# Adjacency steps of 512 columns in three slots, for a hyperbolic graph layer

**Trace summary.** How to read it: one execution, slowest core, us unless ns; L and a number is a source line. 1 busy time by engine, 2 the same in 40 slices (tenths; PEclk the granted TensorE clock), 3 DMA queues, 4 the chain that set the end, 5 groups by cost and what they waited for, 6 DMA issues and landing times.

```text
span 943.0 us, 10206 instructions
## 1 busy us (share of the span) xinstructions
PE 887.1 (94%) x3096; PEld 548.1 (58%) x3096; DVE 781.2 (83%) x1408; ACT 396.7 (42%) x694; POOL 730.6 (77%) x646
## 2 busy tenths in 40 slices
PE   7789999999999999999999999988999999998970
PEld 7645456666666656666666566645665655665640
DVE  4997976698889889888898889866888887988976
ACT  7841534344335443444335433334334443354432
POOL 7560699887988889888987888777887878889740
PEclk9999999999999999999999999998999999998995
DMA  9999999999999999999999999999999999999500
GB/s 204 231 316 305 315 304 307 322 331 337 326 323 325 353 332 330 318 350 338 325 336 318 346 328 324 299 307 294 314 322 321 342 324 313 330 325 322 161 23 22
DMA packets 283909, 282.02 MB, mean 299 GB/s; under 512 B 9936, under 2 KB 281936, under 8 KB 283856
## 3 DMA queue, kind: packets, MB, share of 16 engines
q1 hardware_dynamic: 147056, 140.99, 52.9%
q10 hardware_dynamic: 133920, 132.53, 47.7%
q0 software_dynamic: 2880, 7.87, 2.8%
HBM read 277.15 MB, written 4.19 MB: 298 GB/s over the span
## 4 chain that ended last, share of the span: by engine, by line
PE 78%; DVE 8%; ACT 5%; ACTq 4%; issue 3%; POOL 1%; DMA 0%; SPq 0%; DVEq 0%
PE psum L909 44%; PE psum L922 10%; PE psum L921 10%; PE psum L923 10%; ACTq L278 4%; DVE a_in L370 2%; PE psum L969 2%; ACT L L697 1%; POOL a_low L829 1%; PE psum L970 1%; ACT L L665 1%; ACT a_high L634 1%; ACT u_squared L669 1%; ACT y L657 1%; PE psum L957 0%
## 5 line engine op out<-in xcount | busy, mean ns | idle before, releaser
L829 POOL TENSOR_TENSOR a_low<-a_in,a_high 128x512 fp32r<-128x512 f32 x472 | 588.9, 1281 | 121.3 <-ACT a_high L634 121.0
L370 DVE STREAM_TRANSPOSE a_in<-a_in 128x2048 f32<-128x2048 f32 x256 | 575.0, 2288 | 90.2 <-DMA a_in<-adj 88.9
L909 PE MATMUL psum<-a_in,L 128*128 128x512 f32 x1104 | 520.1, 599 | 0.0
L634 ACT ACTIVATE a_high<-a_in 128x1024 fp32r<-128x1024 f32 x236 | 246.8, 1056 | 462.0 <-issue 194.8
L909 PEld LDWEIGHTS psum<-a_in,L 128*128 128x128 f32 x1104 | 209.3, 191 | 169.2 <-issue 149.6
L921 PE MATMUL psum<-a_high,L_high 128*128 128x512 f32 x472 | 280.2, 594 | 2.9 <-POOL a_low L829 2.8
L922 PE MATMUL psum<-a_low,L_high 128*128 128x512 f32 x472 | 187.9, 398 | 0.0
L923 PE MATMUL psum<-a_high,L_low 128*128 128x512 f32 x472 | 185.9, 394 | 0.0
L921 PEld LDWEIGHTS psum<-a_high,L_high 128*128 128x128 f32 x472 | 89.7, 190 | 74.0 <-issue 62.8
L922 PEld LDWEIGHTS psum<-a_low,L_high 128*128 128x128 f32 x472 | 89.4, 189 | 66.6 <-issue 55.6
L923 PEld LDWEIGHTS psum<-a_high,L_low 128*128 128x128 f32 x472 | 88.6, 188 | 21.0
(11 more groups left out here) (196 smaller groups left out, 523.8 us busy)
## 6 DMA issues: line engine op xcount, KB each, us to landing
a_in<-adj SPq DMA_DIRECT2D x260, 512.0 KB, 10.7
a_in<-adj ACTq DMA_DIRECT2D x252, 512.0 KB, 12.9
x_rows<-x POOLq DMA_DIRECT2D x32, 128.0 KB, 6.6
x_all<-x SPq DMA_DIRECT2D x28, 128.0 KB, 4.3
out<-y POOLq DMA_DIRECT2D x28, 128.0 KB, 5.7
x_all<-x SPq DMA_DIRECT2D x6, 64.0 KB, 2.4
out<-y SPq DMA_DIRECT2D x6, 64.0 KB, 1.8
x_all<-x ACTq DMA_DIRECT2D x2, 64.0 KB, 2.3
```

Of the source, the lines that this page charges most:

```text
L370: v.transpose(unit, unit).then_inc(unit_turned, 1)
L634: a.activation(a_high[:, h % HIGH_SLOTS, :, :].rearrange("p i (g r) -> p g i r", r=R), a_in[slot][:, :, columns_of(at)].rearrange("p g (i ...
L829: last = g_e.tensor_tensor(a_low[slot][:, :, columns], a_in[slot][:, :, columns], rounded.bitcast(F32), ALU.subtract)
L909: last = t_e.matmul(bank, L[:, UNIT_TILES * w + i, :], a_in[slot][:, :, at + R * i:at + R * (i + 1)], start=begins and i == (SPLIT_TILES i ...
```

**Timings so far.**

- time, median of 3: 942.66 us (930.91 to 945.93)
- profiled execution: time, span: 945.2 us, 943.0 us
- mean granted TensorE clock: 0.976 of full speed
- busy: PE, VectorE, GpSimd, ScalarE: 94%, 83%, 77%, 42%
- packets of the DMA queues: 283,909, nearly all of 1 KB, 282.02 MB
- `a_in<-adj` issues: 260 on SyncE, 252 on ScalarE, 512 KB each
- from issue to landing, median: 10.7 us (SyncE), 12.9 us (ScalarE)
- one transposition of a unit (L370): 2273 ns, 256 of them
- in the chain: four fp32 instructions of L909 (two tiles): 1.72 us
- in the chain: one fp32r matmul of L921, L922 or L923: 0.23 us
- in the chain: scaling of the last rows on ScalarE (L731): 1.65 us

**Computes.**

```python
h = h_add(h_mul(x, embed), embed_bias)
neigh = exp_map_zero(adj @ log_map_zero(h))          # 268 MB of adjacency, read once
out = h_mul(concatenate((x, neigh), axis=1), layer)
out = h_add(out, layer_bias)
x = layernorm(x + out)
```

**Patch.** A step is 512 columns a quadrant, so a packet is 2048 bytes and a step four units; there are three slots of 32 KB, and the first pair's blocks take turns every four units. Rows of two neighbouring pairs now interleave (`h`), and the tile numbers of `x`, `y` and the output follow. Splitting begins at unit 24. The reciprocal square root takes one step of a higher order and one of Newton's in place of three of Newton's. VectorE scales the last rows, table loads of ScalarE are asked for ahead by activations of a column that is not used, and some places in the tables move.

```diff
 GROUPS = ROWS // R
-STEP_COLS = 256
+STEP_COLS = 512
 UNIT_TILES = 4
 UNIT_COLS = UNIT_TILES * R
 PERIOD = 16
-STEPS = PERIOD // 2
+STEP_UNITS = STEP_COLS // UNIT_COLS
+STEPS = PERIOD // STEP_UNITS
...
 V_TILES = 2 * BLOCK_TILES
+
+STEP_TILES = STEP_COLS // R
...
-IN_SLOTS = 6
+IN_SLOTS = 3
...
-SPLIT_FROM = 20
...
-X_SLOTS = (IN_SLOTS - 2, IN_SLOTS)
+X_SLOT = IN_SLOTS - 1
...
-FILLED_BY_SP = 2
+FILLED_BY_SP = 1
...
-FIRST_EVEN, EVEN_PE, EVEN_ACT = 30, 17, 16
+FIRST_EVEN, EVEN_PE, EVEN_ACT = 30, 19, 16
...
-PAIR_PE = dict(project=1)
-PAIR_ACT = dict(lift=0, v_tanh=4, squares=9, log=14, tanh=19,
+PAIR_PE = dict(project=3)
...
-PAIR_DVE = dict(sums=6, y=11, log_argument=16, m_norm=21, coefs=26, residual=AHEAD + 1, variance=AHEAD + 2,
+PAIR_DVE = dict(sums=7, y=11, log_argument=16, m_norm=21, coefs=26, residual=AHEAD + 1, variance=AHEAD + 2,
...
-LAST_ACT = dict(v_tanh=20, squares=23, log=26, tanh=28)
-LAST_DVE = dict(sums=22, y=25, log_argument=28, m_norm=30, coefs=31, residual=31, variance=31, shift=31)
+LAST_ACT = dict(v_tanh=20, squares=23, log=25, tanh=27)
+LAST_DVE = dict(sums=22, y=25, log_argument=28, m_norm=29, coefs=30, residual=31, variance=31, shift=31)
...
-    adj_v = adj.rearrange("(f g j r) (k q c) -> f j k q r g c", g=GROUPS, j=2, r=R, q=QUADS, c=STEP_COLS)
-    x_v = x.rearrange("(f q i r) d -> f q r i d", q=QUADS, i=V_TILES, r=R)
-    out_v = out.rearrange("(f q i r) d -> f q r i d", q=QUADS, i=V_TILES, r=R)
...
+    adj_v = adj.rearrange("(e g j h r) (k q c) -> e h j k q r g c", g=GROUPS, j=2, h=2, r=R, q=QUADS, c=STEP_COLS)
+    x_v = x.rearrange("(e q i r) d -> e q r i d", q=QUADS, i=STEP_TILES, r=R)
+    out_v = out.rearrange("(e q i r) d -> e q r i d", q=QUADS, i=STEP_TILES, r=R)
...
-                step = n // 2
-                return step % 2, 2 * (step // 2) + n % 2
+                step = n // STEP_UNITS
+                return step % 2, STEP_UNITS * (step // 2) + n % STEP_UNITS
...
-            return PAIR_UNITS - 2 if b == 0 else PERIOD * (b + 1)
+            return PAIR_UNITS - STEP_UNITS if b == 0 else PERIOD * (b + 1)
...
-            first, step = V_TILES * (b // 2) + b % 2, 3 - blocks
-            return range(first, V_TILES * (b // 2 + 1), step)
+            ends = STEP_TILES * (b // 4 + 1)
+            return range(ends - STEP_TILES + b // 2 % 2 + 2 * (b % 2), ends, 6 - 2 * blocks)
+
+        def place_of(tile):
+
+            return tile % STEP_TILES // 2
...
-                    if m == 0 and s == X_SLOTS[0]:
+                    if m == 0 and s == X_SLOT:
                         sp.wait_ge(x_turned, PERIOD)
                         sp.wait_ge(x_squared, PERIOD)
-                    wait(sp, unit_multiplied, PAIR_UNITS * m + 2 * (s - IN_SLOTS) + 2)
+                    wait(sp, unit_multiplied, PAIR_UNITS * m + STEP_UNITS * (s - IN_SLOTS + 1))
                     load_adj(sp, m, s, range(QUADS) if m == 0 and s < FILLED_BY_SP else QUADS_OF_SP)
...
-                guess = N.rsq[:, 0:n]
-                v.tensor_scalar(half, clamped, -0.5, None, ALU.mult)
+                guess, z = N.rsq[:, 0:n], N.arg_rec[:, 0:n]
                 step(v.tensor_scalar(guess.bitcast(I32), clamped.bitcast(I32), -0.5, ROOT_GUESS, ALU.mult, ALU.add))
-                for i in range(3):
-                    step(v.tensor_tensor(t, half, guess, ALU.mult))
-                    step(v.tensor_tensor(t, t, guess, ALU.mult))
-                    made = guess if i < 2 or rsq is None else rsq
-                    last = v.scalar_tensor_tensor(out=made, in0=t, scalar=1.5, in1=guess, op0=ALU.add, op1=ALU.mult)
-                    if i < 2:
-                        step(last)
-                return last
+                step(v.tensor_tensor(t, clamped, guess, ALU.mult))
+                v.tensor_tensor(z, t, guess, ALU.mult)
+                step(v.tensor_tensor(half, t, guess, ALU.mult))
+                step(v.scalar_tensor_tensor(out=t, in0=half, scalar=-10.0 / 3.0, in1=z, op0=ALU.add, op1=ALU.mult))
+                v.tensor_scalar(half, clamped, -27.0 / 1024.0, None, ALU.mult)
+                step(v.scalar_tensor_tensor(out=guess, in0=t, scalar=5.0, in1=guess, op0=ALU.add, op1=ALU.mult))
+                step(v.tensor_tensor(t, half, guess, ALU.mult))
+                step(v.tensor_tensor(t, t, guess, ALU.mult))
+                return v.scalar_tensor_tensor(out=guess if rsq is None else rsq, in0=t, scalar=0.5625, in1=guess,
+                                              op0=ALU.add, op1=ALU.mult)
...
+                    if c == PAIRS:
+                        dve.wait_ge(s["shift_made"], c + 1)
+                        for i, t in enumerate(tiles):
+                            last = v.tensor_scalar(y[:, t, :], y[:, t, :], N.scale[:, i:i + 1], N.shift[:, i:i + 1],
+                                                   ALU.mult, ALU.add)
+                        last.then_inc(out_made, 1)
...
-                g = u // 2 - 1 + IN_SLOTS
-                if u % 2 == 0 and IN_SLOTS <= g < PAIRS * PAIR_STEPS:
+                g = u // STEP_UNITS - 1 + IN_SLOTS
+                if u % STEP_UNITS == 0 and IN_SLOTS <= g < PAIRS * PAIR_STEPS:
                     act.wait_ge(unit_multiplied, u)
                     load_adj(act, *divmod(g, PAIR_STEPS), QUADS_OF_ACT)
...
+            prepared = itertools.count()
+
+            def prepare(function):
+
+                n = next(prepared)
+                a.activation(unused[:, n:n + 1], ones[:, :], function)
...
-                    tuple((f"store_{i}", lambda i=i: scale(i)) for i in range(n // STORED))
+                    tuple((f"store_{i}", lambda i=i: scale(i)) for i in range(n // STORED) if c < PAIRS)
...
-                run(((12, take_first_log), (13, take_first_tanh)), g)
+                run(((11, lambda: prepare(ACT.Ln)), (12, take_first_log), (12, lambda: prepare(ACT.Tanh)),
+                     (13, take_first_tanh), (13, lambda: prepare(ACT.Ln))), g)
...
-            load_adj(act, 0, FILLED_BY_SP + 1, QUADS_OF_ACT)
...
-            load_adj(act, 0, X_SLOTS[0], QUADS_OF_ACT)
+            load_adj(act, 0, X_SLOT, QUADS_OF_ACT)
             first = [(w - 4, lambda w=w: scale_L(w)) for w in range(4, PART_UNITS)]
-            first.append((1, lambda: load_adj(act, 0, X_SLOTS[0] + 1, QUADS_OF_ACT)))
             first += [(g - PX_AHEAD + 1, lambda g=g: take_px(g)) for g in range(PX_AHEAD, PERIOD)]
...
-            first += [(HIGH_L_AT + i if kept_whole(w) else HIGH_L_AT + 1 + i // 2, lambda w=w: high_L(w))
+            first += [(HIGH_L_AT + i if kept_whole(w) else HIGH_L_AT + 3 + i // 2, lambda w=w: high_L(w))
```

More of the change, by code:

```diff
@@ L38 @@
 PX_AHEAD = 9
-IN_SLOTS = 6
+IN_SLOTS = 3
 SPLIT_TILES = 2
-SPLIT_FROM = 20
+SPLIT_FROM = 24
 HIGH_SLOTS = 4
@@ L63 @@
 AHEAD = 2 * PERIOD
-FIRST_EVEN, EVEN_PE, EVEN_ACT = 30, 17, 16
+FIRST_EVEN, EVEN_PE, EVEN_ACT = 30, 19, 16
 STORED = 2
-PAIR_PE = dict(project=1)
-PAIR_ACT = dict(lift=0, v_tanh=4, squares=9, log=14, tanh=19,
+PAIR_PE = dict(project=3)
+PAIR_ACT = dict(lift=0, v_tanh=6, squares=9, log=14, tanh=19,
                 store_0=AHEAD + 5, store_1=AHEAD + 6, store_2=AHEAD + 7, store_3=AHEAD + 8)
-PAIR_DVE = dict(sums=6, y=11, log_argument=16, m_norm=21, coefs=26, residual=AHEAD + 1, variance=AHEAD + 2,
+PAIR_DVE = dict(sums=7, y=11, log_argument=16, m_norm=21, coefs=26, residual=AHEAD + 1, variance=AHEAD + 2,
                 shift=AHEAD + 3)
 PAIR_POOL = dict(rest=26)
-SHORT_ACT = dict(lift=0, v_tanh=4, squares=7, log=10, tanh=13, store_0=21, store_1=22, store_2=23, store_3=24)
-SHORT_DVE = dict(sums=6, y=9, log_argument=12, m_norm=15, coefs=18, residual=21, variance=22, shift=23)
+SHORT_ACT = dict(lift=0, v_tanh=5, squares=7, log=10, tanh=13, store_0=21, store_1=22, store_2=23, store_3=24)
+SHORT_DVE = dict(sums=7, y=9, log_argument=12, m_norm=15, coefs=18, residual=21, variance=22, shift=23)
 SHORT_POOL = dict(rest=19)
-LAST_ACT = dict(v_tanh=20, squares=23, log=26, tanh=28)
-LAST_DVE = dict(sums=22, y=25, log_argument=28, m_norm=30, coefs=31, residual=31, variance=31, shift=31)
+LAST_ACT = dict(v_tanh=20, squares=23, log=25, tanh=27)
+LAST_DVE = dict(sums=22, y=25, log_argument=28, m_norm=29, coefs=30, residual=31, variance=31, shift=31)
 LOAD_X, STORE, LAST_X, SHORT_STORE = 8, 14, 26, 30
@@ L90, in __init__ @@
          self.y_sq) = self.views(far, n, (2,) + 10 * (1,))
+        self.arg_rec = far[:, 2 * n:4 * n]
         self.n = n
@@ L113, in graph_layer @@
     PAIRS = BLOCKS // 2
-    assert D == P and N // QUADS // UNIT_COLS == PERIOD and STEP_COLS == 2 * UNIT_COLS and BLOCKS % 2 == 0
-    adj_v = adj.rearrange("(f g j r) (k q c) -> f j k q r g c", g=GROUPS, j=2, r=R, q=QUADS, c=STEP_COLS)
-    x_v = x.rearrange("(f q i r) d -> f q r i d", q=QUADS, i=V_TILES, r=R)
-    out_v = out.rearrange("(f q i r) d -> f q r i d", q=QUADS, i=V_TILES, r=R)
+    assert D == P and N // QUADS // UNIT_COLS == PERIOD and STEP_TILES == 2 * V_TILES and BLOCKS % 2 == 0
```

(31 more changed lines are left out.)

**After the run.** New time over old: 1.100, so slower.

The changed kernel takes 1031.13 us (median; 1027.84 to 1054.69), the kernel before in the same comparison 938.08 us: ratio 1.100, 95% interval 1.091 to 1.109. It is 93 us slower. Ratios and intervals leave out executions over 1.5% longer than the fastest of their kernel, as the one of 1054.69 us.

What follows compares the result with a forecast made beforehand. TensorE was taken to set the pace at 51.6 us a block, with losses only from late transfers or issues. Gains of 15 us and about 1 us of cost gave 943 - 15 + 1, about 928 us, 910 to 948 eight times in ten.

Steps and rivals of the forecast that it cites:

- a gain of 15 us with 1 us of cost: Whole run: late landings 7, start issues 3, root and last rows 3, table loads 2 us; fewer split units cost 1.3.
- The queues move 5 to 10% more: Adjacency transfers: half the packets and issues for the same bytes raises the rate, removing most late landings: 7 us.
- TensorE keeps its 51.6 us a block: Between about 75 and 900 us TensorE sets the pace; the change leaves its 51.6 us a block as it is.
- some 10 us of loss: TensorE's stage before the change: sixteen blocks are 826 us, the run needs about 835, so only some 10 us is loss.
- The slack of 5 us: Adjacency slots: estimated slack between landing, transposition, split and use falls from about 14 to 5 us.
- a slot asked for 25.8 us before its use: Adjacency slots: this lead was the argument against each slot landing too late; a load takes 12.5 us at 337 GB/s.
- The way to be slower that was named: Adjacency slots: each lands just too late, 1 us in 64 slots, 990 us; slower by over 2% had chance 0.10.
- The small terms: Start and tail: four issues instead of six 3 us, early table loads 2 us, shorter root and VectorE scaling 3 us.
- the 5: Start: ScalarE issues four transfers instead of six before the first matmul, 3 us; table loads asked for early, 2 us.
- the 3 forecast for root and scaling: Tail: square root two dependent steps shorter, last rows scaled on VectorE where ScalarE took 1.65 us: 3 us.

**Why the prediction was wrong.**

The forecast was 928 us (910 to 948), a gain of 15 us with 1 us of cost (943 - 15 + 1 is 929); measured were 1031 us, and slower by over 2% had been given a chance of one in ten.

**The main cause.** The adjacency comes through two queues, SyncE's into partitions 0 to 63 and ScalarE's into 64 to 127, and reaches the full rate (335 GB/s in the mean) only while both queues have work, each for its half. Two queues on the same half moved 212 GB/s, as one alone does. With three coarse slots, ScalarE's late requests and the new rows, the queues fall out of step: for 222 us over 70% of the bytes come from one queue, at 212 GB/s, against 2 us before. The parts, each measured: ScalarE's request moved ahead of one rounding gives back 45 us (986 us), the old order of rows 26 us (1005 us), both 63 us (968 us). The remaining 29 us are about what freeing slots in twos costs the kernel before (24 us), though they were not taken apart in the changed kernel. The time rises with the one-queue time, but not in proportion:

```
                                             one queue over 70%    span of the profiled execution
kernel before                                      2 us                 943.0 us
before, slots freed in twos                       36 us                 952.6 us
changed, early request and old rows               76 us                 957.3 us
changed, early request                            88 us                 983.8 us
changed, old rows                                181 us                1002.7 us
changed                                          222 us                1031.4 us
```

The new rows with everything else as before stand outside it (979 us, the size uncertain): there the one trace, of an execution of 1005 us, has 41 us over 70%.

**"The queues move 5 to 10% more."** This failed. The trace shows 372 GB/s in a stretch of 2 us with both queues full, but in stretches of 100 us from 300 to 900 us the mean was 281 to 298 GB/s, less than the 325 GB/s that TensorE's pace asks for. The Trainium skill, Perfetto Trace Analysis, DMA Optimizations, says that larger transfers come nearer to the memory's full rate and that those under 2 KB carry a marked overhead. The trace agrees, by 2%, while both queues have work: 335 GB/s in the mean with packets of 2 KB, 329 with 1 KB in the kernel before, which differs in more than that. That is the smaller effect here. 1 KB packets in the changed kernel made it slower still (1073 us at best), so packet size is not what was lost.

**"TensorE keeps its 51.6 us a block", which left some 10 us of loss in the kernel before.** It didn't keep them, as the data came late. From the end of the 20th unit of four tiles (125.1 us; before 128.3) to the last fp32 matmul (1000.4; before 910.9) it took 875.2 us against 782.6. These 93 us are the whole loss; start and tail gained 4, and the span grew by 88. A slot of four units took 14.8 us where TensorE needs 12.9 and the kernel before 13.3. The loss of the kernel before was read too small as well: by 75 us it had multiplied five units, so sixteen whole blocks were not left. The 236 units behind the 20th are 761 us at 51.6 us for 16, and 782.6 less 761 is 21 us.

**The slack of 5 us, from a slot asked for 25.8 us before its use.** This is the step that failed with the most time in it. It took the load of a slot as 12.5 us, as if it were alone, and the request as made when the slot is free. A request shares the queues with the slot before it: 25.0 us from the first request to the last landing (median), so nothing was left of the 25.8. And half of the requests stand in ScalarE's stream behind a rounding that waits for the next slot's landing and three transpositions (6.7 us in the chain); they came 2.8 us late in the mean. Moving them ahead of it gave back 45 of the 93 us. The start of a request has to be read from the order of the issuing engine's instructions, not from the semaphore that it waits for.

**The way to be slower that was named**, each slot landing a little too late, is what happened: 1.6 us more than before in each of the 59 slots behind the 20th unit is 93 us. It had been sized at 1 us in 64 slots, 990 us in all, and set aside for the 25.8 us.

**Rows mapped anew** had no term in the sum. They cost 26 us in the changed kernel and about 38 us in the kernel before. How the distance of the rows does this stays open. In the changed kernel the rate with both queues at work is nearly the same (335 GB/s, 338 with the old rows), and one queue is alone for longer (222 us against 181). With the early request the new rows cost 18 us, but only 12 us more of one-queue time, so that isn't all of it.

**The small terms.** The start gave 3 us of the 5: the first adjacency matmul came later (50.0 us for 47.3, it waits for a slot of 4.2 MB), but the 20th unit ended 3.1 us sooner. The tail, last fp32 matmul to end, went from 32.1 to 31.0 us, 1 us of the 3 forecast for root and scaling.

**What to carry to other kernels.**

Look at each queue's own bytes, and at the partitions that they go to, before counting on a rate: here a stream that two queues fed into two halves of the partitions was only as fast as its overlap. A request for a freed buffer belongs ahead of any instruction of its engine that waits for later data, the more so the fewer and larger the buffers are. And a slot's slack is counted with the slot before it still in flight.

**What the runs showed of the hardware.**

Transfers of 32 partitions each, with 2 KB packets: one quadrant at a time moved 213 GB/s (150 ns a packet), two queues on opposite halves of the partitions up to 372 GB/s in 2 us and 335 GB/s in the mean; with 1 KB packets 329 GB/s. Two queues that both wrote partitions 64 to 127 moved 212 GB/s with 1 KB packets (0.8 us), no more than one alone (213). The share of busy DMA engines was 1.0 to 1.1 in all of these, so it doesn't tell them apart.

The Trainium skill, DMA: Bandwidth & Descriptors, Issuing engines are not separate DMA queues, says that starting transfers on several engines saves only the sequencer's time of issue. The trace agrees where both queues write the same half: 212 GB/s, against 213 for one queue. The same bytes took 1373 us through one queue and 1031 through two, but the two queues also wrote two halves at once, so this doesn't contradict it. It isn't settled either: no run has one queue write both halves at once, and none has both queues on partitions 0 to 63.
